# A transformer layer on eight cores: two buffers for the sums of K and Q, eight banks for the first products, part of the rotary embedding on VectorE

## The diff under test

`acc` has five places: K and Q for even groups, K and Q for odd groups, and V. The semaphores of the sums, the rope and the conversions are split by parity. The first 16 products (group 0 and K of group 1) go round all eight banks; the first scores, values and output products wait until the products that used their banks are read. In the lists, `add_pairs@0`, `cosine@0`, `rope_sum@0`, `cosine@1` and `rope_sum@1` move from POOL to DVE and `convert.KV@0` from POOL to ACT; `turn_v@0` moves back from before the K products of group 1 to after three Q products; `split_lo.1` moves from the end of attention to behind `z_lo.3`; `load_scales` moves behind the loads of x. `mean_of` lies elsewhere and is set later. Many other steps shift by a few places. The diff, with the lists cut to their first and last lines:

```diff
 PRODUCTS = [(g, w, kb) for g, w in PROJECTIONS for kb in range(KB)]
 PLACE = {p: i for i, p in enumerate(PRODUCTS)}
 BY_ACT = [kb in ON_ACT[w] for g, w, kb in PRODUCTS]
-FIRST_PRODUCTS = 3 * KB
-PRODUCT_BANK = [i % (PJ_BANKS + PT_BANKS if i < FIRST_PRODUCTS else PJ_BANKS) for i in range(len(PRODUCTS))]
+
+FIRST_PRODUCTS = 4 * KB
+PRODUCT_BANK = [i % (8 if i < FIRST_PRODUCTS else PJ_BANKS) for i in range(len(PRODUCTS))]
 
 LATE, LATE_BANKS = 6, 3
...
-norm_x.2 convert.KV@0 convert.Q@0 convert.KV@1 convert.Q@1 set_mask add_pairs@0 cosine@0 sine@0 rope_sum@0
-convert.KV@2 convert.Q@2 add_pairs@1 normed.0@0 cosine@1 sine@1 normed.1@0 normed.2@0 rope_sum@1 convert.KV@3
...
+norm_x.2 convert.Q@0 convert.KV@1 set_mask convert.Q@1 sine@0 convert.KV@2 add_pairs@1 convert.Q@2 normed.0@0
+sine@1 normed.1@0 normed.2@0 convert.Q@3 normed.3@0 add_pairs@2 convert.KV@3 cosine@2 sine@2 normed.1@1 normed.0@1
...
-look.0 moment.0 variance.0 look.1 inverse.0 moment.1 look.2 variance.1 look.3 moment.2 variance.2 inverse.1
-scale.K inverse.2 norm_x.1 norm_x.0 moment.3 variance.3 scale.V scale.Q xt_lo.0 inverse.3 norm_x.3 xt_lo.1 xt_lo.2
-xt_lo.3 paired.K1@0 paired.K2@0 paired.K3@0 paired.Q1@0 paired.Q3@0 paired.V1@0 paired.V2@0 paired.V3@0
-paired.K1@1 paired.K2@1 paired.K3@1 paired.Q1@1 masked.0@0 paired.Q3@1 masked.1@0 recip.0@0 paired.V1@1
...
+look.0 look.1 moment.0 moment.1 variance.0 inverse.0 look.2 norm_x.0 look.3 moment.2 variance.1 variance.2
+inverse.1 xt_lo.0 scale.Q moment.3 variance.3 norm_x.1 inverse.2 inverse.3 norm_x.3 scale.V xt_lo.1 xt_lo.2
+scale.K xt_lo.3 paired.K1@0 paired.K2@0 paired.K3@0 paired.Q1@0 paired.Q3@0 add_pairs@0 paired.V1@0 paired.V2@0
+paired.V3@0 paired.K1@1 paired.K2@1 paired.K3@1 paired.Q1@1 cosine@0 paired.Q3@1 rope_sum@0 paired.V1@1
+paired.V2@1 cosine@1 masked.0@0 paired.V3@1 masked.1@0 recip.0@0 masked.2@0 paired.K1@2 recip.1@0 paired.K2@2
...
+add_out.2@6 out_lo.0@7 out_lo.1@7 add_out.3@6 add_out.0@7 add_out.1@7 add_out.2@7 add_out.3@7 split_lo.0 center.0
+center.1 center.2 center.3 z_lo.0 y.stats z_lo.1 z_lo.2 z_lo.3 split_lo.1 y.var split_lo.2 y.rstd split_lo.3
...
-turn_x.0 turn_x.1 turn_x.2 begin.0 turn_x.3 begin.1 begin.2 begin.3 project.Q0@0 project.Q1@0 project.Q2@0
-project.Q3@0 project.V0@0 project.V1@0 project.V2@0 project.V3@0 turn_v@0 project.K0@1 project.K1@1 project.K2@1
-project.K3@1 project.Q0@1 project.Q1@1 project.Q2@1 scores.0@0 scores.1@0 project.Q3@1 project.V0@1 project.V1@1
-project.V2@1 scores.2@0 project.V3@1 turn.0@0 project.K0@2 scores.3@0 project.K1@2 project.K2@2 project.K3@2
...
+turn_x.0 turn_x.1 turn_x.2 turn_x.3 begin.0 begin.1 begin.2 begin.3 project.Q0@0 project.Q1@0 project.Q2@0
+project.Q3@0 project.V0@0 project.V1@0 project.V2@0 project.V3@0 project.K0@1 project.K1@1 project.K2@1
+project.K3@1 project.Q0@1 project.Q1@1 project.Q2@1 turn_v@0 project.Q3@1 project.V0@1 project.V1@1 project.V2@1
+scores.0@0 project.V3@1 scores.1@0 project.K0@2 scores.2@0 project.K1@2 project.K2@2 scores.3@0 turn.0@0
+project.K3@2 project.Q0@2 turn.1@0 project.Q1@2 project.Q2@2 scores.0@1 turn.2@0 project.Q3@2 scores.1@1
+project.V0@2 turn_v@1 project.V1@2 turn.3@0 project.V2@2 scores.2@1 project.V3@2 project.K0@3 values.1@0
...
             xt_lo = early("xt_lo", [P, KB, S], F16)
             part = early("part", [P, PARTS, S])
             pair = early("pair", [P, 2, S])
-            acc = early("acc", [P, 3, S])
             swapped = early("swapped", [P, 2, S])
             roped = early("roped", [P, 2, 2, S])
             o_codes = early("o_codes_sb", [P, 2, HPG, HID], BF16)
             v_sb = early("v_sb", [P, TT, HD])
             probs = early("probs", [OWN, SM_BUFS, S])
             pt = early("pt", [P, TT, TT, HPG * OWN_T])
+
+            acc = early("acc", [P, 5, S])
             o_hi = early("o_hi", [HD, HPG * OWN], F16)
...
+        code_conv = {w: by_parity(f"{w}_conv") for w in BLOCKS}
+        pj_done, pj_scaled, pj_paired = sem("pj_done"), sem("pj_scaled"), sem("pj_paired")
+        q_summed, cos_set, sin_set, rope_set = (
+            by_parity("q_summed"), by_parity("cosine"), by_parity("sine"), by_parity("roped"))
+        swap_done = sem("swapped")
...
+
+        def done(eng, signals, g):
+            if g >= 0:
+                eng.wait_ge(signals[g % 2], g // 2 + 1)
+
+        def acc_of(g, w):
+            return acc[:, 4 if w == V else 2 * (g % 2) + (w == Q)]
+
         def wait_summed(eng, g, w):
             if w == Q:
-                eng.wait_ge(q_summed, g + 1)
+                done(eng, q_summed, g)
             else:
...
         def add_pairs(eng, ops, g):
             eng.wait_ge(pj_paired, dve_products(place(g, Q, KB - 1)) + 1)
-            after(eng, swap_done, g)
-            after(eng, cos_set, g)
-            ops.tensor_tensor(acc[:, Q], pair[:, 0], pair[:, 1], ALU.add).then_inc(q_summed, 1)
+            after(eng, swap_done, g - 1)
+            done(eng, cos_set, g - 2)
+            ops.tensor_tensor(acc_of(g, Q), pair[:, 0], pair[:, 1], ALU.add).then_inc(q_summed[g % 2], 1)
 
 
         def cosine(eng, ops, g):
@@ -408,17 +429,18 @@
             wait_summed(eng, g, K)
             wait_summed(eng, g, Q)
             after(eng, s_done, TT * (g - 1))
-            ops.tensor_tensor(roped[:, g % 2], acc[:, K:Q + 1], rope[:, 0], ALU.mult).then_inc(cos_set, 1)
+            ops.tensor_tensor(roped[:, g % 2], acc[:, 2 * (g % 2):2 * (g % 2) + 2], rope[:, 0],
+                              ALU.mult).then_inc(cos_set[g % 2], 1)
 
...
             def swap(g):
                 wait_summed(act, g, K)
                 wait_summed(act, g, Q)
-                after(act, rope_set, g)
-                nc.scalar.activation(swapped[0:HALF], acc[HALF:HD, K:Q + 1], ACT.Copy)
-                nc.scalar.activation(swapped[HALF:HD], acc[0:HALF, K:Q + 1], ACT.Copy).then_inc(swap_done, 1)
+                done(act, rope_set, g - 1)
+                both = slice(2 * (g % 2), 2 * (g % 2) + 2)
+                nc.scalar.activation(swapped[0:HALF], acc[HALF:HD, both], ACT.Copy)
+                nc.scalar.activation(swapped[HALF:HD], acc[0:HALF, both], ACT.Copy).then_inc(swap_done, 1)
 
...
                 else:
-                    by, dst = (k_sc if w == K else v_sc)[:, kb, g:g + 1], acc[:, w]
+                    by, dst = (k_sc if w == K else v_sc)[:, kb, g:g + 1], acc_of(g, w)
                     if kb == 1:
                         so_far = part[:, act_products(i - 1) % PARTS]
                         dve.wait_ge(pj_scaled, act_products(i - 1) + 1)
                         if w == V:
                             after(dve, v_turned, g)
                         else:
-                            after(dve, swap_done, g)
-                            after(dve, cos_set, g)
+                            after(dve, swap_done, g - 1)
+                            done(dve, cos_set, g - 2)
                     else:
                         so_far = dst
...
@@ -886,16 +913,20 @@
             def scores(g, n):
                 nn = TT * g + n
                 if n == 0:
-                    pe.wait_ge(rope_set, g + 1)
+                    done(pe, rope_set, g)
+                if nn < 2:
+                    wait_first(4 + nn)
                 after(pe, s_masked, nn - 1)
                 nc.tensor.matmul(s_bank[nn % 2][:, 0:seen(n)], roped[:, g % 2, Q, n * P:(n + 1) * P],
                                  roped[:, g % 2, K, 0:seen(n)], start=True, stop=True).then_inc(s_done, 1)
 
+            def wait_first(b):
+
+                wait_read(pe, [j for j in range(FIRST_PRODUCTS) if PRODUCT_BANK[j] == b][-1])
+
             def wait_turn_bank(i):
-
                 if i < PT_BANKS:
-                    b = PJ_BANKS + i
-                    wait_read(pe, [j for j in range(FIRST_PRODUCTS) if PRODUCT_BANK[j] == b][-1])
+                    wait_first(PJ_BANKS + i)
                 else:
                     pe.wait_ge(pt_copied, i - PT_BANKS + 1)
 
...
             def values(g, half):
                 i, first, end, dst = pv_part(g, half)
                 pe.wait_ge(pt_copied, turn_of(g, end - 1) + 1)
                 after(pe, o_lo_set, g)
+                if i == 0:
+                    wait_first(6)
                 if i == NKV:
...
                 before = nn - 1 if nn < NH - LATE else nn - LATE_BANKS
                 if nn == NH - 1:
                     pe.wait_ge(s_masked, TT * NKV)
+                elif nn == 0:
+                    wait_first(7)
...
                     out(g, int(at))
                 if name == "y" and at == "mean":
-                    pe.wait_ge(y_added, NB * NH)
                     pe.wait_ge(mean_of_set, 1)
                     pe.wait_ge(s_masked, TT * NKV)
                     for nb in range(NB):
+                        pe.wait_ge(y_added, NB * (NH - 1) + nb + 1)
                         last = nc.tensor.matmul(mean_bank[:, 0:OWN], mean_of[:], yt[:, nb], start=nb == 0,
                                                 stop=nb == NB - 1)
```

(83 more changed lines are left out.)

93 lines of the change are left out of this document (22 added, 71 removed).

## The program it belongs to

```python
# x: (2, 512, 512); 32 query heads, 8 key/value heads, head size 128
def dequant(codes, scales):              # codes 0..15, a scale for each 128 rows
    return (codes - 8.0) * repeat(scales, 128, axis=0)

def attn(h):
    q, k, v = h @ dequant(q), h @ dequant(k), h @ dequant(v)
    q, k = rope(q), rope(k)              # even/odd pairs, base 10000
    k, v = repeat(k, 4), repeat(v, 4)    # 4 query heads share one k/v head
    p = softmax(q @ k.T * 128 ** -0.5 + causal)
    return (p @ v) @ dequant(o)

def ffn(h):                              # inner size 1792
    n = h * rsqrt(mean(h * h) + 1e-5) * ln_w
    return (silu(n @ gate.T) * (n @ up.T)) @ down.T

x = x + attn(layernorm(x))
x = x + ffn(layernorm(x))
```

## The kernel as it stood

| what | value |
| --- | --- |
| time, median of 3 runs | 192.06 us |
| the profiled execution's own time | 192.46 us |
| its span on the slowest core (core 2) | 190.7 us |
| spans of the eight cores | 185.2, 184.8, 190.7, 189.7, 186.7, 187.4, 187.7, 185.0 us |
| mean granted clock of the eight cores | 0.982, 0.982, 0.960, 0.970, 0.982, 0.973, 0.982, 0.991 |
| clock in 160 to 180 us | 0.81 on cores 2 and 3, 1.00 on the others |
| busy: PE, DVE, ACT, POOL | 156.8, 151.0, 134.6, 110.8 us |
| lower part of a weight block on DVE (L462) at 148.17 us | 2.20 us |
| the chain from 27.42 to 30.61 us | turning of V (L916, 1.11 us), four products of K (L883, 1.72 us), then VectorE (L684) |
| feed-forward products on the chain | from 153.61 us on |

### Its profile

How to read it: one execution, slowest core, us unless ns; L and a number is a source line. 1 busy time by engine, 2 the same in 40 slices (tenths; PEclk the granted TensorE clock), 3 DMA queues, 4 the chain that set the end, 5 groups by cost and what they waited for, 6 DMA issues and landing times.

```text
span 190.7 us, 3456 instructions; the slowest of 8 cores (184.8 to 190.7 us)
## 1 busy us (share of the span) xinstructions
PE 156.8 (82%) x1090; PEld 109.6 (58%) x1090; DVE 151.0 (79%) x412; ACT 134.6 (71%) x259; POOL 110.8 (58%) x89
## 2 busy tenths in 40 slices
PE   0067858788989999998999999978894599999893
PEld 0056522426357557667468568636573468888781
DVE  1598664687769989998999989989988979776951
ACT  3031656677899889799978899999849387728620
POOL 1057279899999999999999994896410000000000
PEclk9999987999999999999999999999999998888888
DMA  6999999910565646999995006499999000000001
GB/s 140 261 321 339 346 327 332 317 39 0 148 201 206 168 168 199 284 332 319 324 321 211 0 0 223 162 241 313 373 300 361 18 3 0 2 0 0 3 0 55
DMA packets 6066, 35.06 MB, mean 184 GB/s; under 512 B 672, under 2 KB 928, under 8 KB 2976
## 3 DMA queue, kind: packets, MB, share of 16 engines
q1 hardware_dynamic: 6048, 34.84, 56.6%
HBM read 34.57 MB, written 0.26 MB: 183 GB/s over the span
## 4 chain that ended last, share of the span: by engine, by line
PE 36%; DVE 21%; POOL 19%; issue 10%; ACT 8%; DMA 3%; SPq 1%; DVEq 0%; POOLq 0%; ACTq 0%
DVE acc L684 5%; PE bank L970 5%; POOL swapped L416 5%; PE bank L972 5%; PE bank L971 5%; PE bank L883 4%; DVE yt L714 4%; POOL roped L421 4%; PE bank L928 4%; POOL roped L411 3%; PE bank L891 3%; DMA up<-x 3%; PE bank L879 3%; DVE pair L669 3%; POOL acc L403 2%
## 5 line engine op out<-in xcount | busy, mean ns | idle before, releaser
L714 DVE SCALAR_TENSOR_TENSOR yt<-bank,scales_sb,yt 128x128 f32<-128x128 f32 x128 | 35.4, 344 | 2.3 <-PE bank L946 2.1
L684 DVE SCALAR_TENSOR_TENSOR acc<-bank,scales_sb,acc 128x512 f32<-128x512 f32 x32 | 23.9, 748 | 4.0 <-PE bank L883 2.3
L396 POOL TENSOR_SCALAR codes<-codes_in 128x1024 f16<-128x1024 int32 (+1 forms) x16 | 23.6, 1476 | 3.6 <-DMA codes_in<-qkv_codes 2.4
L883 PE MATMUL bank<-xt_hi,codes 128*128 128x512 f16 x60 | 23.6, 393 | 2.3 <-DVE acc L684 1.1
L891 PE MATMUL bank<-roped 128*128 128x128 f32 (+3 forms) x64 | 22.6, 448 | 1.2 <-POOL roped L421 1.2
L883 PE MATMUL bank<-xt_lo,codes 128*128 128x512 f16 x60 | 23.4, 389 | 0.0
L571 ACT ACTIVATE part<-bank,scales_sb 128x128 f32<-128x128 f32 x64 | 18.3, 371 | 6.2 <-PE bank L879 6.0
L446 POOL TENSOR_SCALAR probs<-probs,recips 128x128 f32<-128x128 f32 (+3 forms) x32 | 18.8, 595 | 6.2 <-DVE recips L701 5.7
L669 DVE SCALAR_TENSOR_TENSOR pair<-bank,scales_sb,part 128x128 f32<-128x128 f32 x64 | 18.0, 344 | 3.8 <-PE bank L879 2.6
L879 PE MATMUL bank<-xt_hi,codes 128*128 128x128 f16 x128 | 17.9, 221 | 3.0 <-DVE acc L684 1.9
L946 PE MATMUL bank<-o_hi,o_codes_sb 128*128 128x128 f16 x128 | 17.3, 219 | 2.7 <-issue 1.0
(11 more groups left out here) (105 smaller groups left out, 381.9 us busy)
## 6 DMA issues: line engine op xcount, KB each, us to landing
codes_in<-qkv_codes SPq DMA_DIRECT2D x8, 1024.0 KB, 9.2
codes_in<-o_codes SPq DMA_DIRECT2D x8, 1024.0 KB, 9.0
codes_in<-qkv_codes SPq DMA_DIRECT2D x8, 512.0 KB, 7.5
codes_in<-down_w SPq DMA_DIRECT2D x1, 3584.0 KB, 15.0
up<-up_w SPq DMA_DIRECT2D x3, 1024.0 KB, 14.5
gate<-gate_w SPq DMA_DIRECT2D x3, 1024.0 KB, 12.0
up<-x SPq DMA_DIRECT2D x4, 256.0 KB, 4.5
rope_sb<-rope SPq DMA_DIRECT2D x1, 1024.0 KB, 15.7
```

The costliest lines, as they stand in the source:

```text
L396: last = ops.tensor_scalar(dst, src, -8.0, 1.0, ALU.add, ALU.mult)
L684: last = nc.vector.scalar_tensor_tensor(out=dst, in0=src[:], scalar=by, in1=so_far, op0=ALU.mult, op1=ALU.add)
L714: nc.vector.scalar_tensor_tensor(out=yt[:, nb], in0=out_bank(nn)[:, nb * OWN:(nb + 1) * OWN], scalar=o_sc[:, nb, nn:nn + 1], in1=yt[:, nb] ...
L883: last = nc.tensor.matmul(dst[:], wk[:, kb], xx[:, kb], start=xx is xt_hi, stop=xx is xt_lo)
```

## Forecast, written ahead of the run

TensorE and VectorE taking turns bound the kernel to about 148 us, GpSimd close behind; feed-forward products fill the last 34 us. Sum: -3 + 1 - 0.5 - 1 - 0.3 = -3.8 us, so 188.3 us, between 185.5 and 191.4.

## Measured

Change in run time: -3.0%.

The changed kernel takes 186.56 us, the median of four runs (186.04, 186.21, 186.92 and 201.2), where the kernel before takes 192.18 us; the ratio is 0.9703, with a 95% interval of 0.964 to 0.9766.

What follows compares the result with a forecast made beforehand.

Steps and rivals of the forecast that it cites:

- The early wait: VectorE's wait for group 1's first K product: sixteen products over eight banks and later turning of V take about 3 us off.
- The rope on VectorE: Five rope steps of groups 0 and 1 leave GpSimd: 5 to 6 us on VectorE, mostly in idle time, 1 us charged.
- The later groups: GpSimd runs 11 us less, so later rope sums come earlier for the scores: 0.5 us gained, TensorE being near its limit.
- The end of attention: Lower part of the second weight block, 2.2 us on busy VectorE, moves behind the normalization: 1 us gained.
- The head: Start of the kernel: loading x ahead of the scales gains 0.3 us.
- The second buffer: Second place for group sums of K and Q: no term of its own in the forecast.
- The clock and the slowest core: Slowest core's clock at the end, 0.81, stays or improves; improvement would give up to 3 us more, outside the sum.

## Review

### Why the prediction was right in its time, and wrong in some of its terms

The forecast was 188.3 us, 3.8 us less; measured were 186.56 us, 5.6 us less, and in a second measurement of both kernels a ratio of 0.9805, 3.7 us less. (Times of single instructions below are medians over the eight cores of one trace, where no core is named; they come from several chips, and two traces of the changed kernel differ by 0.6 us at the last sum of the attention output, 142.6 and 143.2 us.) The main cause is a new order of steps on the engines, in two stretches. After the V sums of group 2 the rest of attention takes 94.0 us instead of 96.6, 2.6 us less, and this goes with the lists alone: six kernels with the new lists, with rope, buffers, banks, head or the turning of V put back, took 93.4 to 94.0 us there, and two with the old lists and the new buffers and banks 96.5 and 96.6. Before that point 1.6 us are gained (0.8 by the changed kernel's second trace), and only if three things come together: the later turning of V of group 0, the eight banks, and the rope of groups 0 and 1 on VectorE. Undone singly they made the attention output 3.7, 1.5 and 4.0 us later than the 143.2 us of the second trace, and the V sums of group 2 ended at 53.1, 50.8 and 53.8 us, later than the 50.2 of the kernel before.

That a sum of 3.8 us met a measured 3.7 is in part luck. The terms for the time up to the V sums of group 2 make 2.3 us, where 0.8 to 1.6 were found; the term for the groups after them is 0.5 us, where 1.5 were found.

- **The early wait, counted at 3 us.** Before, the first K product of group 1 stood on TensorE behind the turning of V of group 0, and VectorE stood still. This was right and somewhat small: with the turning alone put back ahead of those products the kernel took 191.03 us, 1.001 of the time before, and the attention output ended 3.7 us later. The later turning needed the eight banks: with the first twelve products over four banks instead of sixteen over eight, the ratio was 0.9901 and the output 1.5 us later. Core 4 before and after, the start of VectorE's K sums of group 1:

```profile
28.51 0.75 DVE L684 SCALAR_TENSOR_TENSOR acc<-bank,scales_sb,part 128x512 f32<-128x512 f32 x1 [2.92 <-ACT part L574]
```

```profile
25.20 0.74 DVE L711 SCALAR_TENSOR_TENSOR acc<-bank,scales_sb,part 128x512 f32<-128x512 f32 x1
```

- **The rope on VectorE, counted as 1 us lost and 0.5 us won by GpSimd. This step failed.** It had the move as a small cost. With the five rope steps back on GpSimd the changed kernel took 190.12 us, 0.999 of the time before, and its output ended 4.0 us later (147.2 against 143.2). In this order of steps the rope sum of group 1 is due early, and GpSimd, at 2.36 us a step instead of 1.21, delivers it at 45.3 instead of 42.9 us; TensorE waits for it and for the normalizations behind it on GpSimd, and VectorE for TensorE. The error was to charge VectorE's added work to the path and to look for the worth of GpSimd's relief in the later groups, where there is none: from the V sums of group 2 to the rope sum of group 7 it is 75.3 us with the rope on GpSimd, and 75.9 and 75.7 in the changed kernel's two traces. Nor does the estimate of 5 to 6 us for the five steps on VectorE follow from the 0.75 us for 512 columns that it names: these make 6.75 us. The groups of the changed kernel's slowest core add up to 7.1 us (0.7, 4.0 and 2.4), because one cosine product took 2.66 us beside a conversion on GpSimd. But the move is no gain of its own: with these steps moved in the old lists the kernel was 2.7% slower (196.2 us). Since undoing either this or the turning takes the whole gain, the terms can't be added up.

- **The later groups, counted at the 0.5 us of GpSimd's relief. This step failed too.** TensorE was taken as near its own limit there. From the V sums of group 2 to the rope sum of group 7 the kernel before takes 77.4 us and the changed one 75.9 (both medians over the cores), 1.5 us less, of which 1.1 us lie between the V sums of groups 2 and 3 (14.2 and 13.1 us). It isn't GpSimd's relief, as said above, and with the old lists it is 77.4 us with the rope on either engine. Which moved step of groups 2 to 7 brings this was not tried.

- **The end of attention, counted at 1 us.** From the rope sum of group 7 to the last output sum it is 19.1 us before and 18.1 after, 1.1 us. It fits the lower part of the second weight block (2.3 us on VectorE) leaving this stretch: on core 4 it starts 16.2 us before the last output sum ends, and after the change 4.9 us after it. But some of it is given back behind that sum, which the forecast left out: from there to the end of the span the quickest core takes 39.7 to 39.9 us in the three traces with the old lists and 40.1 to 41.0 in the eight with the new ones. A kernel with that step alone put back was not run, so neither part is shown to be its doing.

- **The head (loads, norms and conversions before the first sum), counted at 0.3 us.** This was small. With the old head in the changed kernel the attention output ended at 143.8 us, 0.6 and 1.2 us later than in the changed kernel's two traces. The old head lets the norm of the fourth tile of x on VectorE meet a conversion on GpSimd: in four traces with it this norm took 1.46 to 2.25 us on three or four of the eight cores, and in the seven traces with the new head 0.55 us on every core.

- **The second buffer** was counted with the early wait. It is not what carries the gain: with one buffer, and one cosine moved ahead, the ratio is 0.9804. A small worth is left open: the attention output then ended 1.1 us later, and the median core's span was 185.0 us instead of 184.2, but the slowest core's was the same.

- **The clock and the slowest core.** In the two profiled executions the median core's span fell from 187.05 to 182.75 us, 4.3 us, the slowest core's from 190.7 to 185.1, 5.6 us. The slowest core before, core 2, was late twice. Its norm of the fourth tile of x took 2.24 us beside a conversion on GpSimd, on core 4 0.55 us, before GpSimd's conversion began. Core 2, then core 4:

```profile
14.05 2.24 DVE L751 TENSOR_SCALAR up<-up,moments,rstd 128x512 f32<-128x512 f32 x1
```

```profile
14.11 3.07 POOL L396 TENSOR_SCALAR codes<-codes_in 128x2048 f16<-128x2048 int32 x2 [1.48 <-DMA codes_in<-qkv_codes]
```

```profile
14.15 0.55 DVE L751 TENSOR_SCALAR up<-up,moments,rstd 128x512 f32<-128x512 f32 x1
```

  And its feed-forward products, from 151.5 to 187.5 us, took 36.0 us against 33.2 in the median. The windows of core 2 and of core 4 (PEclk is the third number from the end):

```profile
160.00:170.00 10.00, 10.00 (x42) 8.33 (x41) 8.49 (x6) 5.61 (x6) 0.00 (x0) 0.81 0.00 1
```

```profile
160.00:170.00 10.00, 10.00 (x48) 8.26 (x47) 8.00 (x6) 6.59 (x7) 0.00 (x0) 1.00 0.00 1
```

  At a granted clock of 0.81, between the levels of 1.2 and 2.4 GHz, TensorE is as busy and does fewer products. After the change all cores have 1.00 from 160 us on. The forecast named this as up to 3 us more that it did not count; the surplus of the slowest core over the median one is 1.3 us (5.6 less 4.3), and with the spans of the changed kernel's executions of 186.04 and 186.21 us (median core 183.9 and 183.7, slowest 184.2 and 184.4 us) it would be 3.3 and 2.9 us. All four timed runs of the kernel before took 191.89 to 192.32 us, so its time was no accident of one run, though their clocks are not known. In the second measurement the slowest core gained 3.7 us and the median one 3.0, a surplus of 0.7 us. What keeps the low clock away after the change is open.

The Trainium skill, page "TensorE: Matmul & The Clock Gate", section "Seeing it yourself", tells of a peak-current limiter that takes a whole die to 13/16 of the clock. The value agrees with the 0.81 here; the extent doesn't, since only cores 2 and 3 of their die had it and cores 0 and 1 had 1.00.

### What to carry to other kernels

Where every engine runs a fixed list and the lists are interleaved, time an event in the middle of the run (a sum of group 2) on every core: what lies before it and what lies after it can then be judged apart, and a number that is the same in all variants points to what they share. Do not price a step that moves between engines by its duration alone: ask when its result is due on the others and what stands behind it there. Changes that remove one limit each, an early wait, a slow producer, a missing bank, can be worth nothing alone and all of the gain together, so undo each from the finished kernel as well as adding it to the old one.

### What the runs showed of the hardware

A rope product on VectorE beside GpSimd's work takes more than twice its time. Core 4 after the change, VectorE and then GpSimd:

```profile
28.60 1.24 DVE L432 TENSOR_TENSOR roped<-acc,rope_sb 128x1024 f32<-128x1024 f32 x1
...
30.86 1.22 DVE L443 TENSOR_TENSOR roped<-roped,swapped 128x1024 f32<-128x1024 f32 x1
...
33.59 2.66 DVE L432 TENSOR_TENSOR roped<-acc,rope_sb 128x1024 f32<-128x1024 f32 x1
```

```profile
31.03 2.17 POOL L424 TENSOR_TENSOR acc<-pair 128x512 f32<-128x512 f32 x1 [2.26 <-DVE pair L696]
33.28 1.90 POOL L417 TENSOR_SCALAR codes<-codes_in 128x2048 f16<-128x2048 int32 x1
```

The 1.24 us product ran alone. The one at 33.59 began while GpSimd's conversion was running, to 35.18 us: 1.59 us of waiting and 1.2 of work make 2.8, about its 2.66. The other way round GpSimd's pair sum at 31.03, 1.27 us elsewhere, began within VectorE's rope sum and took 2.17. The Trainium skill, page "SBUF — State Buffer", section "Who interferes with whom", says that a VectorE instruction with two inputs in SBUF contends with a GpSimd instruction that reads SBUF. The rows agree, both ways.

Early in the run the granted clock falls towards 0.50, the level of 1.2 GHz, in a stretch in which TensorE has little to do (6.80 of 10 us from 30 to 40 us on core 0), and what this costs depends on when in the stretch it falls. On two cores after the change, 0 and 6, it was 0.59 and 0.57 from 36 to 40 us, and their V sums of group 2 ended at 50.3 and 49.9 us, against 48.2 to 48.6 us on five cores with a clock of 1.00 there (the sixth, core 5, was late from the head on). Core 0, then core 4, over 4 us: TensorE is about as busy (3.38 and 3.34 us) with half the products (7 and 15), at a clock of 0.59 and 1.00.

```profile
36.00:40.00 4.00, 3.38 (x7) 1.65 (x8) 3.04 (x12) 2.31 (x7) 2.25 (x2) 0.59 0.87 249
```

```profile
36.00:40.00 4.00, 3.34 (x15) 1.58 (x16) 3.90 (x13) 2.31 (x7) 2.36 (x2) 1.00 0.95 327
```

Those five had it down to 0.50 to 0.59 from 28 to 32 us, while VectorE was busy without a gap (4.00 of 4 us), and their V sums of group 1 ended at 36.7 to 37.1 us, like those of cores 0 and 6 (37.2 and 36.9). The 1.5 us lost between the two sums make cores 0 and 6 the slowest after the change.
